# An adaLN block on eight cores: bias terms and the gates' clamp on VectorE, a changed order of the first maxima, fillers inside the modulations

### What does this kernel compute?

```python
mod = (_silu(c) @ wmod).reshape(16, 6, 1, 256)
sa, ca, ga, sb, cb, gb = (mod[:, i] for i in range(6))
ga = (2 * (ga >= 0) - 1) * jnp.maximum(jnp.abs(ga), 0.25)     # the clamp of the gates
gb = (2 * (gb >= 0) - 1) * jnp.maximum(jnp.abs(gb), 0.25)
h = _layernorm(x) * (1 + ca) + sa
x = x + ga * attention(h, WQ, WK, WV, WO)      # 16 heads, causal, 1024 tokens, softmax with row maximum
h = _layernorm(x) * (1 + cb) + sb
x = x + gb * ffn(h, W1, b1, W2, b2)            # (h @ W1.T + b1) @ W2.T + b2, no nonlinearity, 8 groups
```

### What was edited?

The bias row: before, GpSimd spread b1 over 128 columns and TensorE multiplied that by W2 in eight products. After, VectorE forms the sum over kt of w2[kt] x b1[kt] in eight steps, and TensorE sums it over partitions with one product by ones. The clamp of the gates goes from GpSimd (four steps for each batch element) to VectorE (three). The second modulation has a filler of 480 columns ahead of each of its four groups of short products, the first ahead of two of four, and the two fillers behind the first are gone. All job lists are new: on TensorE the first two maxima's scores come ahead of the transposes of the second half, and on VectorE a weight split comes ahead of the second half's normalisation. VectorE also has two more waits ahead of new statistics.

```diff
 PE_ORDER = """
-GvMNavMaMNMvNMvrNmMNEEqqNEEMqqqqEENVrEENEEMvvNEMEGMEENEEVENEEMVVrMEEvvNEENqqMEEVEEMENVEEMEVVrENEE
+GvMMvaaNvMMMNvNrmMEEMEEENqqEMNqqEENVrMEEqqEMMGMEvvMEENVEENVrENEEVNEvNEvqqNENEVEEEMVEEMaEMVVrEMEE
...
 DVE_ORDER = """
-RRRRRRRRBBRRxRRxxxRXRRRRRRRRRRRRRRRRRRRxxRRxRxRRXiRRnRRRRRRRRRRRRRRRRnRiRiRRRRRRRRRRiRnRRRRRiRRR
-RRRRRnRyRRRRRRyRRyyRYRRRRRRRRRRRRRRiRRRRRRiRRRRRRRRRRRRRRnRRRiRRRRRRRRRnRRRRiRRRRRRRRRiiRRRynyRR
-RiyRRRRRRRyRYRRiRRnRiRyRyyyYRRRRRRSRCSRCRRR
+BlFlRRRRRRRgRxBxRxxRRRXRRRRgRRRxRRRRRRgRxRRRRRRxRRxRRRXRiRRnRRgRRRRRRgRtRRRiRRRRtRinRRRRRRRRRRin
+RRRgRRRRtRRRRRRtntRtRtytRRiRRRyRRRyRRRRRRRRyRRYRRRRRRRRRRiRiRRRRRRRRRRRRnRRRRiRiRRRRRRRRRnRRiRR
+RRRRRRRRRiRiRnyRyRRyRRRRRRRyRYRiRRRnRRyyRRyyYiRRRRRSRSCCRRRR
...
-            def modulation(norm):
+            def modulation(norm, fill):
 
                 if norm == 1:
                     pe.wait_ge(modb_loaded, 16)
+                    pe.wait_ge(w_hi, 1)
                     take_dve_banks("m", 1)
                 for i in (2 * norm, 2 * norm + 1):
                     for oh in range(DH):
                         at = B * (DH * i + oh)
+                        if norm or oh:
+                            keep_clock_up(1, mod_bank(norm)[:, 32:HALF], fill[0], fill[1][:, 32:HALF])
                         for dh in range(DH):
...
             def ff_bias():
 
-                pe.wait_ge(w12_loaded, 32)
-                pe.wait_ge(b1_repeated, 1)
+                pe.wait_ge(bias_step, KT + 1)
                 take_dve_banks("b", 0)
-                for kt in range(KT):
-                    last = nc.tensor.matmul(dve_bank("b", 0)[:, 0:D], b1_rep[:, kt, :], w12[:, 1, kt, :],
-                                            start=(kt == 0), stop=(kt == KT - 1))
-                last.then_inc(dve_filled, 1)
+                nc.tensor.matmul(dve_bank("b", 0)[:, 0:D], ones, bias_terms, start=True, stop=True).then_inc(dve_filled, 1)
...
-            modulation(0)
-            keep_clock_up(2, ps_out[:, :], *zeros)
+            modulation(0, zeros)
...
+                if half > (0 if s else 1) and t == 0:
+                    dve.wait_ge(c_means if s else a_means, HT * half)
...
+            def bias_term(kt):
+
+                if kt == 0:
+                    dve.wait_ge(b_loaded, 32)
+                    dve.wait_ge(w12_loaded, 32)
+                    ins = nc.vector.tensor_scalar(bias_terms, w12[:, 1, 0, :], b1_sb[:, 0:1], None, ALU.mult)
+                else:
+                    dve.wait_ge(bias_step, kt + 1)
+                    ins = nc.vector.scalar_tensor_tensor(out=bias_terms, in0=w12[:, 1, kt, :], scalar=b1_sb[:, kt:kt + 1],
+                                                         in1=bias_terms, op0=ALU.mult, op1=ALU.add)
+                ins.then_inc(bias_step, 1)
+
+            def clamp_gates(b, step):
+
+                g = gates[:, b, :]
+                if step == 0:
+                    dve.wait_ge(act_read, read_by_act("G", b))
+                if b + step > 0:
+                    dve.wait_ge(gate_step, 3 * b + step)
+                if step == 0:
+                    ins = nc.vector.tensor_scalar(gate_sign[:, :], g, 0.0, 0.5, ALU.is_ge, ALU.subtract)
+                elif step == 1:
+                    ins = nc.vector.scalar_tensor_tensor(out=g, in0=gate_sign[:, :], scalar=4.0, in1=g,
+                                                         op0=ALU.mult, op1=ALU.mult)
+                else:
+                    ins = nc.vector.scalar_tensor_tensor(out=g, in0=g, scalar=0.5, in1=gate_sign[:, :],
+                                                         op0=ALU.max, op1=ALU.mult)
+                ins.then_inc(gate_step, 1)
...
-            low_part(2)
-            finish_norm_a(1)
-            low_part(3)
             dve.wait_ge(consts_ready, 3)
...
-            def clamp_gates(b, step):
-
-                g = gates[:, b, :]
-                if step == 0:
-                    pool.wait_ge(act_read, read_by_act("G", b))
-                if b + step > 0:
-                    pool.wait_ge(gate_step, 4 * b + step)
-                if step == 0:
-                    ins = nc.gpsimd.tensor_scalar(gate_sign[:, :], g, 0.0, 0.5, ALU.is_ge, ALU.subtract)
-                elif step == 1:
-                    ins = nc.gpsimd.tensor_tensor(g, g, gate_sign[:, :], ALU.mult)
-                elif step == 2:
-                    ins = nc.gpsimd.tensor_scalar(g, g, 4.0, 0.5, ALU.mult, ALU.max)
-                else:
-                    ins = nc.gpsimd.tensor_tensor(g, g, gate_sign[:, :], ALU.mult)
-                ins.then_inc(gate_step, 1)
-
-            def repeat_bias():
-
-                pool.wait_ge(b_loaded, 32)
-                nc.gpsimd.tensor_copy(b1_rep, b1_sb[:, :].unsqueeze(2).broadcast_to([P, KT, P])).then_inc(b1_repeated, 1)
```

More of the change, by code:

```diff
@@ L48, in steps_of @@
     return 8 if pass_at(p)[1] else 4
+JOINED = [p for p in range(PASSES) if pass_at(p)[1]]
 STEP_AT = [(p, k) for p in range(PASSES) for k in range(steps_of(p))]
@@ L96 @@
 PE_ORDER = """
[L97 to L101, removed]
@@ L102 @@
-EMEMEVEMEEVEENEVrNEEMEVMEEEffMEEEVENMEEEVEEMEENEVEEMEMEVVNEEEwwEEEMVENEEwwEEMVrMEEMEVEEMEVNEEEVE
-EMEVEENEVVNEMEEVEMEEVEENEMEVEEMEVENEEwEEEwccrVVEEEffEEEwEEVVEEwEEfEEfEEVEEVEEEzEEVEEEzEEEVVVEEzV
-VczwwcKwwfffTfTffffKKKK
+GvMMvaaNvMMMNvNrmMEEMEEENqqEMNqqEENVrMEEqqEMMGMEvvMEENVEENVrENEEVNEvNEvqqNENEVEEEMVEEMaEMVVrEMEE
+NEPMNPENEMEVNEEPMEENPNVENEEVEENVraMENVVENEEEMEVEEMVEENqqNEEVEEMENqqNEEVENMEEVEEMEMEVEEENNavvNEEV
+rMaqMEqNEVNEEEMVENVEENvvMEEVMEEMvvNEqqEEMNqqEEMVEEMEVrEMMEEVEEEMVMEENqqEMEVEMEEwEEwEEVVMEEwEEwME
@@ L105 @@
+EqqMEEMVENEEVrNENEEVNEEqqEMEMVrEEMVENEEMEVEENEVENEEbEENEVENEMEVEENVrENEEVNEEENVENEEMEVNEEEVEMEcE
+MVrVENEENvvEMEVEEMEEMEVEEMrVENEEVNEEEMVEENEVEEMEVEMEVEMcNEEVENEEMEEVrENEEVVNEEEffEMEEVMEEEMVEMEM
+EEVEVNEEMEVNEEEVNENEEVrNEEEffEEENEMEVEEENVEMEENVEMEEVENEENVEEwwEENEVNEEEwwEENVEEMEVrMEENEVEMEEVE
+ENEVEMEVVEENEMVEENEVEEEMNEEVENEEVEENEwEEEwccrVVEEEfwEEwEEEfEEVVEEfEEfEEVEEEzEEVEEVEEEzEEEVVVEEzV
+VczKwwcwwffffTKKKTffffK
 """
 ACT_ORDER = """
-dXXXHXdXXHdXXXhXXXhXXXXXXhXXXXXXXXXXXXXoXXXXXXXXXXXXXXXXXoXXHhXXXXXXXXXXXXXXXXoXXXHXXXXXXXXXoXXX
@@ L108 @@
[L108 to L111, removed]
+XdXXHdXXXdHXXXXXXhXXXXXXXhXXXXXXXXXXXXhXXoXXXXXXXXXXXXXXXXoXhHXXXXXXXXXXXXXXXoXXHXXXXXXXoXXXXXXX
+XhXXXhXXXXXXXXXXXXXHXXXHXXXXXXXXXohXXXXXXXXXXXXXXXXXXXXhXXhXXXXXXXXXXXXXXXoXXhXXXXXXXXXXXXXXXXXX
@@ L112 @@
+hXXXXXXXXXXXXXXXoXXXXXXXXXXXXXXXXXXXXXXXXXXoXhXXXXXXXXXXXXXXoXXXXXXXXXXXoXXXXXXXXXXXXXoXXXXXXXXX
+XXXXXoXXXXXXXXXXXXXXXXXXXXXXXXXXXXXXoXXXXXXXXXXXXXXXXXXXXXXXXXoXXXXXXXXXXXXXXXXXXXXXXXXXXXXXXXXX
+XXoXXXXXXXXXXXXXXXXXzXXzXXXX
 """
 DVE_ORDER = """
-RRRRRRRRBBRRxRRxxxRXRRRRRRRRRRRRRRRRRRRxxRRxRxRRXiRRnRRRRRRRRRRRRRRRRnRiRiRRRRRRRRRRiRnRRRRRiRRR
-RRRRRnRyRRRRRRyRRyyRYRRRRRRRRRRRRRRiRRRRRRiRRRRRRRRRRRRRRnRRRiRRRRRRRRRnRRRRiRRRRRRRRRiiRRRynyRR
-RiyRRRRRRRyRYRRiRRnRiRyRyyyYRRRRRRSRCSRCRRR
+BlFlRRRRRRRgRxBxRxxRRRXRRRRgRRRxRRRRRRgRxRRRRRRxRRxRRRXRiRRnRRgRRRRRRgRtRRRiRRRRtRinRRRRRRRRRRin
@@ L117 @@
+RRRgRRRRtRRRRRRRtntRtRtytRRiRRRyRRRyRRRRRRRRyRRYRRRRRRRRRRiRiRRRRRRRRRRRRnRRRRiRiRRRRRRRRRnRRiRR
+RRRRRRRRRiRiRnyRyRRyRRRRRRRyRYRiRRRnRRyyRRyyYiRRRRRSRSCCRRRR
 """
 POOL_ORDER = """
-ZcLnZcLlnklkIcZknkZNkcgkkcknlkkgkkclLgnkkkZcLkIcglNZlknLZkkLkZdnlklkdklknbnlJkkOkklnkknnkkklkkkk
-kkkgkkAnkkkkkkndkkkkdngdkkkkgJdOknkAkkJOgggkkdkkAeeYY
+ZLZnZLknlIklknkkkNnZlkkZglkgkZkLknkkZIkLkZlNkknLkglLknlkldkdkkllnknkklkgnJOnkkkkgkknkAkklkkkkknk
+kkkkknkdkdkknkkkkgdgJdOnkkAkkgJOkkkgkdgAeeYY
 """
 SP_ORDER = """
-xdWWdndssnqlnWxnUopsoWiWjnspoulqupRusisnijopuoijpjlnqsUssiqRRlnqsjouulspniopunoniqusopnolpunjnii
@@ L124 @@
-oojjppuRiiupjjOnoipujojpiujnuiOjO
+dxddnWxWsnsqlUnoWsRnpsWoluRnpoiqWUpiopisnqjsolijspujjuunslsoqinsnpqlujRosRpnoniupuioujnsponliqjo
+jpiouuniupjpojiinjpOjunopijiujuOO
 """
@@ L301, in adaln_block @@
         b1_sb = bias_gated[:, 0:KT]
-        b1_rep = o_num[:, 1].rearrange("p h s -> p (h s)").rearrange("p (k q) -> p k q", k=KT)
+        bias_terms = o_num[:, 1, 0, 0:D]
+        ones = o_num[:, 1, 1, 0:P]
         c_rep = o_num[:, 0, 0, :].rearrange("p (h b q) -> p h b q", h=DH, b=B)
@@ L368, in adaln_block @@
         rows_ready = [sem(f"rows_ready{i}") for i in range(3)]
-        picks_ready, last_inverted, b1_repeated, warm_ready = (
-            sem(n) for n in ("picks_ready", "last_inverted", "b1_repeated", "warm_ready"))
+        picks_ready, last_inverted, bias_step, warm_ready = (
+            sem(n) for n in ("picks_ready", "last_inverted", "bias_step", "warm_ready"))
         w_hi, w_low, h_hi, h_low = (sem(n) for n in ("w_hi", "w_low", "h_hi", "h_low"))
@@ L532, in move_numerators @@
                 if p == 2:
-                    sp.wait_ge(gate_step, 4 * B)
+                    sp.wait_ge(gate_step, 3 * B)
                 if p == 4:
@@ L973, in _ @@
                 elif job == "m":
-                    modulation(item)
+                    modulation(item, short)
                 elif job == "G":
@@ L1177, in join_maxima @@
             def join_maxima(i):
```

(40 more changed lines are left out.)

### Where does the old version spend its time?

One profiled execution on the slowest core, in us unless ns is written; L12 is line 12 of the kernel. 1 busy time (PEld: TensorE's weight loads), 2 busy tenths in 40 slices (PEclk: granted clock), 3 DMA queues, 4 the chain that ended last, 5 costly groups with the idle time before them and its releaser, 6 DMA issues.

```text
span 294.0 us, 6461 instructions; the slowest of 8 cores (289.1 to 294.0 us)
## 1 busy us (share of the span) xinstructions
PE 281.2 (96%) x2128; PEld 126.0 (43%) x2128; DVE 240.7 (82%) x737; ACT 203.2 (69%) x419; POOL 140.6 (48%) x218
## 2 busy tenths in 40 slices
PE   7898989999999999999999999989999999999986
PEld 2646434536532254425353244333333332644564
DVE  4758987999998989897879999998988989235692
ACT  2023328777398898788849898987978788688221
POOL 4106515996767864254057053462231437627531
PEclk9799968999999999999999999999999999999999
DMA  6917612661327623345944115230033421102004
GB/s 116 317 63 185 202 55 85 135 217 43 93 74 169 173 63 89 105 119 138 258 114 123 44 57 131 76 110 23 2 120 86 165 74 30 39 12 88 2 1 143
DMA packets 29461, 30.41 MB, mean 103 GB/s; under 512 B 7028, under 2 KB 24436, under 8 KB 29428
## 3 DMA queue, kind: packets, MB, share of 16 engines
q1 hardware_dynamic: 28468, 29.26, 35.9%
q10 hardware_dynamic: 960, 0.74, 0.8%
HBM read 17.55 MB, written 10.60 MB: 96 GB/s over the span
## 4 chain that ended last, share of the span: by engine, by line
PE 69%; DVE 13%; ACT 5%; POOL 5%; issue 4%; DMA 3%; ACTq 1%; SPq 0%; POOLq 0%
PE ps_out L708 19%; PE ps_exp L677 13%; PE ps_max L658 9%; PE ps_max L764 8%; DVE scratch L1167 7%; PE ps_exp L755 6%; ACT probs L1000 3%; DMA hT_c<-in_wmod 3%; PE ps_exp L897 3%; PE ps_exp L784 2%; PE ps_exp L719 1%; PE ps_max L797 1%; POOL probs L1378 1%; PE ps_max L908 1%; DVE mx_low L1174 1%
## 5 line engine op out<-in xcount | busy, mean ns | idle before, releaser
L1000 ACT ACTIVATE probs<-ps_exp 128x512 f32<-128x512 f32 (+2 forms) x320 | 156.5, 559 | 29.0 <-PE ps_exp L677 27.1
L1167 DVE CUSTOM_DVE_ANT_0 scratch<-ps_max,causal 128x128 bf16<-128x128 f32 (+3 forms) x256 | 109.8, 484 | 10.3 <-PE ps_max L658 10.0
L1174 DVE TENSOR_REDUCE mx_low<-ps_max 128x2 f32<-128x1024 f32 x64 | 76.3, 1218 | 4.4 <-PE ps_max L658 3.8
L708 PE MATMUL ps_out<-probs,v_ones 128*32 128x512 f32 (+3 forms) x768 | 77.3, 483 | 1.1 <-POOL probs L1378 0.7
L677 PE MATMUL ps_exp<-q_stack,k_stack 64*128 64x512 f16 (+3 forms) x384 | 74.8, 330 | 0.4
L658 PE MATMUL ps_max<-k_stack,q_stack 62*128 62x512 f16 (+3 forms) x384 | 65.3, 332 | 1.7 <-DVE mx L1167 1.0
L1378 POOL TENSOR_SCALAR_AFFINE_SELECT probs<-probs 128x512 f32<-128x512 f32 x64 | 40.2, 636 | 47.9 <-ACT probs L1000 47.4
L677 PEld LDWEIGHTS ps_exp<-q_stack,k_stack 64*128 64x128 f16 x384 | 24.6, 94 | 55.2 <-ACT probs L1000 41.2
L658 PEld LDWEIGHTS ps_max<-k_stack,q_stack 62*128 62x128 f16 x384 | 19.6, 94 | 32.8 <-issue 13.1
L708 PEld LDWEIGHTS ps_out<-probs,v_ones 128*32 128x32 f32 x768 | 16.9, 108 | 26.1 <-issue 18.6
L1401 POOL TENSOR_TENSOR rstd<-rstd,exponent 128x4 f32<-128x4 f32 (+1 forms) x9 | 8.7, 962 | 37.5 <-DVE rstd L1208 37.5
(11 more groups left out here) (118 smaller groups left out, 315.4 us busy)
## 6 DMA issues: line engine op xcount, KB each, us to landing
qk_parts<-stage SPq DMA_DIRECT2D x36, 128.0 KB, 2.4
outputs<-o_raw SPq DMA_DIRECT2D x14, 256.0 KB, 2.6
xa<-in_x SPq DMA_DIRECT2D x6, 512.0 KB, 6.3
q_stack<-qk_parts SPq DMA_DIRECT2D x12, 192.0 KB, 3.9
k_stack<-qk_parts SPq DMA_DIRECT2D x12, 192.0 KB, 4.5
w<-in_w SPq DMA_DIRECT2D x2, 1024.0 KB, 7.4
o_rden<-reciprocals SPq DMA_DIRECT2D x14, 128.0 KB
o_num<-outputs SPq DMA_DIRECT2D x14, 128.0 KB
```

The lines of the kernel that those rows point to most:

```text
L708: last = nc.tensor.matmul(bank[32 * h:32 * h + 32, first:end], v_ones[:, b, j, at:at + 32], probs[:, n % RING, h, first - HALF + width:end ...
L1000: nc.scalar.activation(probs[:, n % RING, at:4:2, 0:width] if heads > 1 else probs[:, n % RING, at, 0:width], act_bank("E", i)[:, 0:heads ...
L1167: ins = nc.vector.tensor_tensor_reduce(scratch[:, first // 2, x, at:at + width], ps_max[:, first + x, at:at + width], causal[:, HALF - wid ...
L1174: nc.vector.tensor_reduce(mx_low[:, p % 2, :, evens[0], t], ps_max[:, first:first + 2, 0:width], AX_X, ALU.max).then_inc(dve_read, 1)
```

### How fast was the old version?

| | before |
|---|---|
| median of 3 runs | 294.19 us (293.75 to 294.91) |
| profiled execution, its own time | 295.72 us |
| span of its slowest core (3) | 294.0 us; all cores 289.1 to 294.0 us |
| mean granted TensorE clock by core, 0 to 7 | 0.994 0.993 0.993 0.983 0.994 0.988 0.993 0.994 |
| busy on core 3: TensorE / VectorE / ScalarE / GpSimd | 281.2 / 240.7 / 203.2 / 140.6 us |
| DMA rate over the span | 103 GB/s |

### What was predicted before the run?

TensorE was taken to bound the kernel nearly everywhere, VectorE close behind from 60 to 200 us. 294.2 - 3.2 (bias row) + 0.9 (fillers) - 1.7 (clock) - 0.3 (weight split) + 1.3 (waits) = 291.2 us, range 288.8 to 294.3.

### Faster or slower?

New time over old: 0.9756, so faster.

The kernel after takes 287.31 us (median) against 294.19 us before: 0.9756 of the time before, 95% interval 0.972 to 0.979, or 6.9 us less. Forecast were 291.2 us, with a range of 288.8 to 294.3 us.

What follows compares the result with a forecast made beforehand.

Steps and rivals of the forecast that it cites:

- The bias row: Bias row's products on TensorE: 14 of 16 instructions go, 3.2 us off an engine without slack.
- four new fillers in the second modulation: Second modulation on TensorE: four added fillers of 480 columns, at most 0.9 us added.
- The cost on VectorE: Before about 120 us on VectorE: clamps 5.1 us and bias terms 3.8 us, some 9 us of added work.
- Waits of TensorE: New waits of TensorE for VectorE, which takes up clamps and bias terms with little idle time: 1.3 us charged.
- a weight split moved to an earlier place: Weight split moved into VectorE's early idle time: may be worth 0.3 us.
- The clock: Around the second modulation's sixteen short products, 36 to 40 us on core 3, and just after: clock holds, 1.7 us regained.
- The way to a slower kernel: VectorE's 9 us don't fit, maxima come late, TensorE waits some 6 us, clock falls: 296 us; chance of slower 0.16.

### Why the forecast had the direction right and the size wrong

**The main cause of the gain.** TensorE bounds this kernel, so every microsecond that it stands idle, runs at half clock or works on something needless comes out of the time. The largest parts are fewer waits of TensorE and a shorter bias row. By medians over the eight cores, TensorE's idle time in the first 260 us fell from 7.2 to 4.0 us (3.2 us: 1.25 us of it between 22 and 60 us, 1.5 us between 60 and 200 us), the bias row's products became shorter (3.0 us), the clock stopped falling between 22 and 60 us (1.7 us on the typical core), and the tail from the last projection to the end went from 17.1 to 16.7 us (0.4 us). That is 8.3 us, beside 7.2 us between the median spans, from a core's first instruction to its last (290.9 and 283.7 us), and 6.9 us between the timed medians. The forecast charged up to 0.9 us for four new fillers in the second modulation, and so much would account for most of the difference, but the runs don't show it: with the fillers as before, the kernel was no faster (median span 284.0 us). The account closes to about 1 us, no better.

**The bias row: right.** The forecast took 14 of 16 instructions of the row for 3.2 us of an engine without slack. With eight products put back into the kernel after, and nothing changed elsewhere, a core at full clock had a span of 286.9 us instead of 283.9 us.

**The cost on VectorE: near, in part by luck.** Forecast were 5.1 us of clamps and 3.8 us of bias terms; the trace has 5.7 and 3.8 us. The forecast took its price from weight splits on VectorE of the same width, mean 0.63 and 0.97 us. These are means of three, of which one was stretched by its neighbour on GpSimd: the undisturbed ones took about 0.4 and 0.68 us (shown at the end), by which the clamps would have come to 2 x (0.4 + 2 x 0.68) = 3.5 us. The clamps in their turn were stretched: their first step, put at 0.63 us, took 1.26 us, and the other two, put at 0.97 us, took 0.85 and 0.73 us.

**Waits of TensorE: wrong, and the main miss.** The forecast charged 1.3 us of new waits of TensorE for VectorE, since VectorE was busy for 98 of the 110 us from 90 to 200 us. They fell by 3.2 us instead, so this one term was off by 4.5 us, more than the whole shortfall of 3.9 us between the gain forecast (3.0) and measured (6.9). For the changed lists the forecast had nothing on the side of gain but 0.3 us for a weight split moved to an earlier place, which no run tried alone. With the old job lists the charge would have been right: with everything changed but the lists, idle time went from 7.2 to 8.4 us, and only 1.2 us were gained (ratio 0.996, 0.9928 to 0.9992). The error was to price the moved work and to treat the new lists as a way to soften that price. They were a change of their own: alone they gave 3.1 us (ratio 0.9893, 0.9837 to 0.995), with 1.0 us less idle time and, per core, 1.2 us less lost to the clock. The two scores of maxima ahead of the second half's transposes, for instance, are what TensorE does while VectorE still normalises that half: before it waited 1.1 us there, after it does not wait (that this place alone is worth as much was not tried by itself). Waits to be had stood in the view of waits before the change: 1.1 us for the second half's normalised tiles and 0.7 us for GpSimd's masks. A third, 1.4 us in the last transposes, shows that a wait taken away is not all gain: it fell to 0.2 us, but the tail that it lies in became only 0.4 us shorter.

**Two halves that need each other.** The ratios of the two parts multiply to 0.9893 x 0.996 = 0.985, but the whole is 0.9756; some 2.8 us come only with both. By the intervals of the three ratios this is uncertain by about 2 us, an estimate, so that it is there is likely and its size is not known. The traces show two places for it. With the new lists alone TensorE idled 2.0 us or more between 60 and 120 us instead of 0.65, and the clamps' return to GpSimd alone brought that idle time back on all eight cores: GpSimd's masks then come behind its clamps. That this idle time costs as much at the end was not resolved by the timed runs (ratios 0.9749 and 0.9732); the median spans were 285.2 and 284.3 us, and those of cores at full clock over four executions 284.9 and 284.2 us. And with all but the lists changed the clock fell on six of the eight cores of the profiled execution.

**The clock: the size right for the typical core, the reason only half.** Forecast were 1.7 us, and before all eight cores had a dip of that cost between 22 and 60 us, two of them a double one; after, none had, nor in a second run of the same kernel. Over all timed executions the clock cost the average core 2.2 to 2.4 us before and 0.4 to 0.6 us after. The forecast put this down to the fillers between the second modulation's short products. With the old lists these fillers stood there and the clock still fell on six of eight cores; with the new lists and the fillers as before it fell on 4 of 16 cores in two runs, with the new lists and the new fillers on none of 32 in four runs. Counted over all timed executions, and over the whole span, 135 of 152 cores had a dip before, 45 of 80 with the new fillers and the old lists, 28 of 56 with the new lists and the old fillers, and 18 of 128 with both. So each of the two takes away a part, both together nearly all, and which is the larger is not shown. What the lists changed there is TensorE's idle time, 2.1 us between 22 and 60 us before and 1.0 us with the new lists alone. On a core of the kernel before that reads:

```profile
24.20 0.74 PE L719 MATMUL ps_exp<-ident,xa 128*128 128x128 f32 x4 [1.15 <-DVE xa L1215]
...
37.37 0.93 PE L658 MATMUL ps_max<-k_stack,q_stack 62*128 62x384 f16 x4 [0.84 <-DVE mx L1167]
```

(start, duration, instructions, and in brackets the idle time before them and what ended it). After, the same core waited at most 0.49 us at a time from 22 to 60 us, and its clock stayed at the upper of its two levels, 2.4 GHz. With the old lists and the new fillers the first filler itself came 0.9 us late: it writes a bank that VectorE has yet to read, so it waits with the rest. The gaps don't decide it alone: with all but the lists changed, two of eight cores kept the full clock with the same gaps as the others, and the four dips with the new lists and the old fillers came on cores that had no wait above 0.35 us between 22 and 60 us. The Trainium skill, page "TensorE: Matmul & The Clock Gate", section "What's actually happening", says that the throttled state is the default and that activity releases it. The runs fit it in so far as less idle time (2.1 to 1.0 us, dips on 28 of 56 cores instead of 135 of 152) and more filler work (dips on 45 of 80) both went with fewer dips; what exactly decides between two cores with the same waits is left open.

**The way to a slower kernel** that the forecast named, VectorE's 9 us pushing back the maxima, did not come: VectorE was busy for 134.6 of 140 us from 60 to 200 us, before for 126.0, so the new work went into time in which it had been idle, and TensorE's idle time there fell from 2.9 to 1.3 us.

### What carries over to other kernels?

Where engines run fixed lists, a changed list is to be priced like changed work: take the view of waits of the engine that bounds, ask of each wait whether the new list puts ready work in front of it, and count what does as a possible gain. A neighbour at 96% busy cost nothing here, since its results came before they were needed, and it is the bounding engine's idle time that says so. Count dips of the clock over several executions: one profile had six cores of eight with a dip where ten executions had 45 of 80. When work moves off an engine, look also at what stood behind it there: 6.9 us less on GpSimd between 60 and 120 us took 1.3 us of waits from TensorE, though GpSimd with that work was busy for only 36.2 of the 60 us.

### What did the runs show of the hardware that was not expected?

A weight split on VectorE took two to three times as long beside GpSimd's work. Before, on core 3, VectorE:

```profile
35.96 1.12 DVE L1289 TENSOR_SCALAR w_split<-probs 128x512 f16<-128x512 f32 x1
37.12 1.54 DVE L1292 SCALAR_TENSOR_TENSOR w_split<-probs,w_split 128x512 f16<-128x512 f32 x1
```

and GpSimd at the same time:

```profile
35.53 1.27 POOL L1448 TENSOR_TENSOR gates_sb<-gates_sb,o_num 128x512 f32<-128x512 f32 x1
36.96 1.15 POOL L1435 TENSOR_TENSOR hT_split<-hT_whole,hT_split 128x512 f16<-128x512 f32 x1 [0.16 <-ACT hT_split L1049]
```

The other two splits of the same core, at 13 us with no work on GpSimd beside them, took 0.39 and 0.68 us on average. After, with the first split moved to a place where GpSimd had been idle, on core 2:

```profile
21.45 0.43 DVE L1320 TENSOR_SCALAR w_split<-probs 128x512 f16<-128x512 f32 x1
```

Before, the first split ended 0.28 us after GpSimd's clamp step (36.80 us), the second 0.55 us after GpSimd's subtraction (38.11 us), as if each had got on only then. By the means of the groups the two forms fell from 633 and 968 ns before to 402 and 681 ns after. With all but the lists changed, the clamps are off GpSimd and its subtraction falls on the first split. Now that one is stretched, again to 0.28 us past GpSimd's end (35.73 us), and the second, beside an idle GpSimd, is not (core 0):

```profile
34.76 1.25 DVE L1320 TENSOR_SCALAR w_split<-probs 128x512 f16<-128x512 f32 x1
36.05 0.69 DVE L1323 SCALAR_TENSOR_TENSOR w_split<-probs,w_split 128x512 f16<-128x512 f32 x1
```

```profile
34.58 1.15 POOL L1475 TENSOR_TENSOR hT_split<-hT_whole,hT_split 128x512 f16<-128x512 f32 x1 [1.39 <-ACT hT_split L1049]
```

The Trainium skill, page "SBUF — State Buffer", section "Who interferes with whom", says that a VectorE instruction with two SBUF inputs contends with a GpSimd one that reads SBUF, and that a tensor_scalar, which has one, can contend too when it runs in a mode that uses both ports; for that mode it says that the engine which issues first holds the shared ports for the whole instruction and the other is blocked. The traces agree in the three stretched splits (1.12, 1.54 and 1.25 us), each of which began behind a GpSimd instruction and ended 0.28 to 0.55 us after it. So a clamp step on GpSimd had also slowed VectorE, in the stretch in which TensorE then waited 0.83 us for a maximum. How much of that wait it caused is not shown: with the new lists and the clamps back on GpSimd, TensorE's idle time between 22 and 60 us was 0.7 us, no more than after.

The first clamp step on VectorE (compare, then subtract, 128x512 f32) took 1257 ns, where the two behind it, with two tensor inputs each, took 854 and 732 ns. Here too it is the neighbour and not the operation. In the kernel after, core 2, a memset of GpSimd began beside it:

```profile
33.56 1.27 DVE L1303 TENSOR_SCALAR o_num<-gates_sb 128x512 f32<-128x512 f32 x1
```

```profile
33.60 0.95 POOL L1563 MEMSET k_stack<- 128x1024 f32 x1
```

and so it was at its second place (1.24 us at 80.67 us, the memset from 80.68 us). With all but the lists changed, the first place has such a memset as well (1.26 us); the second has none, and there the same instruction, beside a tensor_scalar of GpSimd, took a third of the time (core 0):

```profile
56.32 0.42 DVE L1303 TENSOR_SCALAR o_num<-gates_sb 128x512 f32<-128x512 f32 x1
```

The same held on all eight cores of that run (1.26 to 1.27 us, then 0.41 to 0.42 us). Why the memset holds it up and this tensor_scalar does not is open, since both began within 0.04 us of it.
